# The measurement's first three quarters in the program of the last superposition, and the columns of half two kept on chip

### What does this kernel compute?

```python
f = jnp.cos(phase) * strength[..., None]          # phase between the parts i and j
sup_r = jnp.einsum('bijd,bjd->bd', f, R)          # the superposition
sup_i = jnp.einsum('bijd,bjd->bd', f, I)
norm = jnp.sqrt(jnp.sum(sup_r ** 2 + sup_i ** 2, axis=-1, keepdims=True) + 1e-08)
mr = sup_r @ meas_Mr.T - sup_i @ meas_Mi.T        # the measurement (after division by norm)
mi = sup_r @ meas_Mi.T + sup_i @ meas_Mr.T
amp = jnp.sqrt(mr ** 2 + mi ** 2)
z = gelu(_ln(amp @ post_W.T + post_b, post_g, post_be))
h = jnp.maximum(jnp.concatenate([z, r_x], axis=1) @ W_top1 + b_top1, 0.0)
y = jnp.maximum(h @ W_top2 + b_top2, 0.0) @ W_top3
```

### What does the change do?

The program `measurement` is gone. Its work stands at the end of `attend_and_project`: the weights are copied to a scratch tensor early, loaded and split under the last pieces of the superposition, and quarter 0, 1 and 2 are multiplied between the transposes of the last tiles. Their squares, sums, roots and splits are dealt out to fixed pieces (`OUT_TURNS`, `AMP_TURNS`) on ScalarE and VectorE; the sums and roots lie in two PSUM banks and a quarter's four are rooted and split at once. Quarter 3 follows the last transposes. The four tiles of half two stay on chip instead of the last two, and the four of half one are loaded back from HBM. The weights and constants of `top` are loaded, and its weights split, in the same program. Of the 32 pieces of half one, 22 instead of 24 now lie under the output projection of half two, and 10 instead of 8 under its plane products.

```diff
...
-    KEPT = TILES - 2
-    EARLY = 3
+    KEPT = BT
+    SHARES = (3, 3, 3, 3, 3, 3, 2, 2), (2, 1, 1, 2, 1, 1, 1, 1)
+    QUARTER = N512 // 2
+    QUARTERS = TILES * P // QUARTER
+    SPLIT_AT, NEGATE_AT = 33, 37
+    OUT_TURNS = [(0, 0, 40), (0, 1, 41), (0, 2, 43), (0, 3, 44), (1, 0, 46), (1, 1, 48), (1, 2, 49), (1, 3, 50),
+                 (2, 0, 54), (2, 1, 55), (2, 2, 57), (2, 3, 58)]
+    AMP_TURNS = [(0, 45), (1, 51), (2, 60)]
...
+        def quarter_cols(q):
+            if q < 2:
+                return (wo_high, wo_low)[q][:].rearrange("p e k f -> p (e k f)").rearrange("p (x k f) -> p x k f", x=2, f=QUARTER)
+            return late_cols_2[:] if q == 2 else late_cols
+
+        def out_sq(q):
+            return out_sq_0[:] if q < 2 else spare[:, 3 * QUARTER * KB:4 * QUARTER * KB].rearrange(
+                "p (s a f) -> p s a f", s=2, a=2)
+
+        def kept_cols(t):
+            return quarter_cols(t // 2)[:, :, :, t % 2 * P:(t % 2 + 1) * P]
...
+                if n == MODS - 1 and 6 <= U < 6 + ENC:
+                    sp.dma_start(wm_scr[U - 6], w_meas[:, U - 6]).then_inc(meas_copied, 16)
...
-            for v in range(HALF_U + SLOTS, SUPS):
-                load_z(v)
-                if v == HALF_U + SLOTS:
+            sp.wait_ge(meas_copied, 16 * ENC)
+            for e in range(ENC):
+                sp.wait_ge(z_part, part_of(PAIRS - 3, 2, 1) if e == 0 else part_of(PAIRS - 1, 0, 1))
+                sp.dma_start(meas_low[e].bitcast(F32), wm_scr[e]).then_inc(meas_ld[e], 16)
+            load_z(HALF_U + SLOTS)
+            for q in range(2):
+                if q == 0:
                     sp.wait_ge(a_low_done, PLANES * PAIRS)
                     sp.wait_ge(z_part, part_of(PAIRS - 1, PLANES - 1, 1))
-                    sp.dma_start(spare[:, 0:2 * HALF_ROWS], w_meas.rearrange("p e k f -> p (e k f)")).then_inc(meas_ld, 16)
-            sp.wait_ge(meas_ld, 16)
+                else:
+                    load_z(HALF_U + SLOTS + 1)
+                    for slot in range(3):
+                        sp.wait_ge(z_stored[slot], stores_until(2 * PAIRS - 1, slot))
+                sp.wait_ge(stored, 64 * (q + 1))
+                for x in range(2):
+                    sp.dma_start(quarter_cols(q)[:, x].bitcast(F32), sup_scr[:, x, :, q * QUARTER:(q + 1) * QUARTER]
+                                 ).then_inc(sup_ld[q], 16)
+            for v in range(HALF_U + SLOTS + 2, SUPS):
+                load_z(v)
+            sp.wait_ge(out_done, 2 * KB)
+            for i, w in enumerate(top_weights):
+                sp.dma_start(top_raw[i], w).then_inc(top_raw_ld[i], 16)
+            sp.wait_ge(unit_done, SUPS)
+            sp.dma_start(h1x[:], h1x_scr.rearrange("h p m b -> p h m b")).then_inc(top_ld, 16)
+            sp.dma_start(bp_rows[:], b_post.partition_broadcast(P)).then_inc(top_ld, 16)
+            sp.wait_ge(top_ld, 16 * (len(top_consts) + 2))
...
+            def meas_split(e):
+                act.wait_ge(meas_ld[e], 16)
+                act.wait_ge(z_part, part_of(PAIRS - 1, e, 1))
+                nc.scalar.copy(meas_high[e], meas_low[e].bitcast(F32)).then_inc(meas_high_done, 1)
+
+            def meas_negate():
+                act.wait_ge(z_part, part_of(PAIRS - 1, 2, 1))
+                act.wait_ge(meas_high_done, ENC)
+                nc.scalar.mul(meas_high[2], meas_high[1].bitcast(F32), -1.0).then_inc(neg_done, 1)
+                act.wait_ge(meas_low_done, ENC)
+                nc.scalar.mul(meas_low[2], meas_low[1].bitcast(F32), -1.0).then_inc(neg_done, 1)
+
+            def out_squares(q, m):
+                i = q * KB + m
+                act.wait_ge(out_done, i + 1)
+                if i >= 2:
+                    act.wait_ge(amp_summed, i - 1)
+                if i == 0:
+                    act.wait_ge(stored, 32 * KEPT)
+                nc.scalar.activation(out_sq(q)[:, i % 2], banks[:, i % 2 * 2:i % 2 * 2 + 2, 0:QUARTER], ACT.Square
+                                     ).then_inc(out_squared, 1)
+
+            def amplitudes(q):
+                both_banks = banks[:, 4:6].rearrange("p a f -> p (a f)")
+                act.wait_ge(amp_summed, KB * (q + 1))
+                nc.scalar.activation(both_banks, both_banks, ACT.Sqrt).then_inc(amp_rooted, 1)
+                act.wait_ge(amp_rooted, q + 1)
+                nc.scalar.copy(amp[q][:, 0], both_banks.rearrange("p (k f) -> p k f", k=KB)).then_inc(amp_high_done, 1)
+
+            def measured(i):
+                for q, m, at in OUT_TURNS:
+                    if at == i:
+                        out_squares(q, m)
+                for q, at in AMP_TURNS:
+                    if at == i:
+                        amplitudes(q)
+
+            def top_split():
+                act.wait_ge(unit_done, SUPS)
+                for i in range(3):
+                    n = top_weights[i].shape[2]
+                    act.wait_ge(top_raw_ld[i], 16)
+                    nc.scalar.copy(top_high[:, i, :, 0:n], top_raw[i]).then_inc(top_high_done, 1)
...
+            turn_high(HALF_H + 1)
             inverse(1)
             pair_squares(0)
             for h in range(HALF_H, HSTEPS):
-                i = EARLY * (h - HALF_H)
+                own_pieces = shares(0, h - HALF_H)
                 if h > HALF_H:
                     evict_a(h, 0)
-                piece(i)
+                piece(own_pieces[0])
                 if h > HALF_H:
                     evict_a(h, 1)
-                if h + 1 < HSTEPS:
-                    turn_high(h + 1)
-                piece(i + 1)
+                    if h + 1 < HSTEPS:
+                        turn_high(h + 1)
+                piece(own_pieces[1])
                 evict_a(h, 2)
-                piece(i + 2)
+                for i in own_pieces[2:]:
+                    piece(i)
...
             for i in range(4 * HALF_U, 4 * SUPS):
                 piece(i)
+                if i == SPLIT_AT:
+                    meas_split(0)
+                    meas_split(1)
+                elif i == NEGATE_AT:
+                    meas_negate()
+                measured(i)
             lengths(TILES - 1)
             columns(TILES - 1)
+            top_split()
+            for m in range(KB):
+                out_squares(QUARTERS - 1, m)
+            amplitudes(QUARTERS - 1)
...
+
+            def meas_split(e):
+                dve.wait_ge(meas_high_done, e + 1)
+                nc.vector.tensor_tensor(meas_low[e], meas_low[e].bitcast(F32), meas_high[e].bitcast(F32), ALU.subtract
+                                        ).then_inc(meas_low_done, 1)
+
+            def out_sums(q, m):
+                i = q * KB + m
+                dve.wait_ge(out_squared, i + 1)
+                if m == 0 and q:
+                    dve.wait_ge(amp_low_done, q)
+                elif m == 0:
+                    dve.wait_ge(z_part, part_of(PAIRS - 1, PLANES - 1, 1))
+                nc.vector.tensor_tensor(banks[:, 4 + m // 2, m % 2 * QUARTER:(m % 2 + 1) * QUARTER],
+                                        out_sq(q)[:, i % 2, 0], out_sq(q)[:, i % 2, 1], ALU.add).then_inc(amp_summed, 1)
+
+            def amplitudes_low(q):
+                dve.wait_ge(amp_high_done, q + 1)
+                nc.vector.tensor_tensor(amp[q][:, 1],
+                                        banks[:, 4:6].rearrange("p a f -> p (a f)").rearrange("p (k f) -> p k f", k=KB),
+                                        amp[q][:, 0].bitcast(F32), ALU.subtract).then_inc(amp_low_done, 1)
+
+            def measured(i):
+                for q, at in AMP_TURNS:
+                    if at + 1 == i:
+                        amplitudes_low(q)
+                for q, m, at in OUT_TURNS:
+                    if at == i:
+                        out_sums(q, m)
+
+            def top_split():
+                for i in range(3):
+                    n = top_weights[i].shape[2]
+                    dve.wait_ge(top_high_done, i + 1)
+                    nc.vector.tensor_tensor(top_low[:, i, :, 0:n], top_raw[i], top_high[:, i, :, 0:n].bitcast(F32),
+                                            ALU.subtract).then_inc(top_low_done, 1)
...
             for i in range(4 * HALF_U, 4 * SUPS):
                 piece(i)
+                if i == SPLIT_AT:
+                    meas_split(0)
+                elif i == SPLIT_AT + 1:
+                    meas_split(1)
+                measured(i)
             columns_low(TILES - 1)
+            top_split()
+            for m in range(KB):
+                out_sums(QUARTERS - 1, m)
+            amplitudes_low(QUARTERS - 1)
...
+            def measure(q, m):
+                i = q * KB + m
+                if i >= 2:
+                    pe.wait_ge(out_squared, i - 1)
+                if q < 2:
+                    pe.wait_ge(sup_ld[q], 32)
+                elif m == 0:
+                    pe.wait_ge(low_done, 4 * q + 4)
+                columns = quarter_cols(q)
+                part = slice(m * P, (m + 1) * P)
```

(219 more changed lines are left out.)

### Where does the old version spend its time?

One profiled execution on the slowest core, in us unless ns is written; L12 is line 12 of the kernel. 1 busy time (PEld: TensorE's weight loads), 2 busy tenths in 40 slices (PEclk: granted clock), 3 DMA queues, 4 the chain that ended last, 5 costly groups with the idle time before them and its releaser, 6 DMA issues. The chain is left out here.

```text
span 3068.0 us, 34157 instructions
## 1 busy us (share of the span) xinstructions
PE 2755.0 (90%) x13272; PEld 2311.8 (75%) x13272; DVE 1741.7 (57%) x1717; ACT 1271.7 (41%) x2204; POOL 505.4 (16%) x259
## 2 busy tenths in 40 slices
PE   8999999999799999999969999999799878940488
PEld 6878888788688788887858887888688666830386
DVE  3352233522334422344226898999967799879625
ACT  2132221322212322123222777877764577545421
POOL 4000000000000000000011676777632100000000
PEclk9999999999899999999989999999899988975699
DMA  5324433244433343333444655555457546632300
GB/s 181 96 90 137 151 124 96 90 137 151 158 97 96 131 143 131 97 96 129 142 144 121 182 164 166 146 154 158 162 216 274 178 165 216 237 115 90 130 11 22
DMA packets 263481, 423.92 MB, mean 138 GB/s; under 512 B 12233, under 2 KB 195321, under 8 KB 252306
## 3 DMA queue, kind: packets, MB, share of 16 engines
q1 hardware_dynamic: 220258, 339.17, 34.6%
q10 hardware_dynamic: 41872, 82.32, 7.5%
q0 software_dynamic: 1184, 0.18, 0.1%
HBM read 320.96 MB, written 104.86 MB: 139 GB/s over the span
## 5 line engine op out<-in xcount | busy, mean ns | idle before, releaser
L271 DVE TENSOR_TENSOR enc_w_low<-enc_raw,enc_w_high 128x1024 fp32r<-128x1024 f32 x272 | 332.9, 1224 | 954.3 <-ACT enc_w_high L179 954.3
L179 ACT CAST enc_w_high<-enc_raw 128x1024 fp32r<-128x1024 f32 x272 | 286.1, 1052 | 1120.9 <-PE enc_banks L24 1120.8
L22 PE MATMUL enc_banks<-enc_w_high,enc_x_high 128*128 128x512 f32 x1024 | 400.5, 391 | 28.0 <-DVE enc_w_low L271 28.0
L22 PE MATMUL enc_banks<-enc_h_high,enc_w_high 128*128 128x512 f32 x1024 | 400.4, 391 | 8.8 <-DVE enc_h_low L343 8.8
L23 PE MATMUL enc_banks<-enc_w_low,enc_x_high 128*128 128x512 f32 x1024 | 400.2, 391 | 0.0
L24 PE MATMUL enc_banks<-enc_h_high,enc_w_low 128*128 128x512 f32 x1024 | 400.2, 391 | 0.0
L24 PE MATMUL enc_banks<-enc_w_high,enc_x_low 128*128 128x512 f32 x1024 | 400.1, 391 | 0.0
L23 PE MATMUL enc_banks<-enc_h_low,enc_w_high 128*128 128x512 f32 x1024 | 399.8, 390 | 0.0
L900 ACT ACTIVATE att_pv<-att_v,att_wts 128x128 f32<-128x128 f32 x976 | 292.8, 399 | 0.7 <-POOL att_wv_low L1221 0.7
L1221 POOL TENSOR_TENSOR att_wv_low<-att_w_raw,att_wv_high 128x256 fp32r<-128x256 f32 x16 | 18.4, 1159 | 1542.9 <-ACT att_wv_high L849 1542.8
L22 PEld LDWEIGHTS enc_banks<-enc_w_high,enc_x_high 128*128 128x128 f32 x1024 | 193.3, 189 | 68.3 <-DVE enc_w_low L271 28.5
(11 more groups left out here) (241 smaller groups left out, 5197.0 us busy)
## 6 DMA issues: line engine op xcount, KB each, us to landing
enc_raw<-w_enc SPq DMA_DIRECT2D x256, 512.0 KB, 3.5
rows<-s_scratch SPq DMA_DIRECT2D x64, 1024.0 KB, 6.0
s_scratch<-enc_h_rows ACTq DMA_DIRECT2D x32, 1024.0 KB, 4.9
o_scratch<-att_pv ACTq DMA_DIRECT2D x64, 256.0 KB, 3.6
rows<-o_scratch SPq DMA_DIRECT2D x16, 1024.0 KB, 5.8
pos_z<-z_scratch SPq DMA_DIRECT2D x16, 1024.0 KB, 6.5
enc_raw<-x_st SPq DMA_DIRECT2D x16, 512.0 KB, 4.5
enc_raw<-w_top1x SPq DMA_DIRECT2D x16, 512.0 KB, 3.5
```

The lines of the kernel that those rows point to most:

```text
L22: pe.matmul(out, w_high, x_high, start=first, stop=False)
L179: nc.scalar.copy(w_high[:, ring], raw[:, slot(n)]).then_inc(high_done, 1)
L271: nc.vector.tensor_tensor(w_low[:, ring], raw[:, slot(n)], w_high[:, ring].bitcast(F32), ALU.subtract).then_inc(low_done, 1)
```

### How fast was the old version?

| | us |
|---|---|
| median of three runs | 3068.68 (3068.4 to 3069.36) |
| the profiled execution, its time | 3070.21 |
| the profiled execution, its span | 3068.0 |
| TensorE busy in the span | 2755.0 (90%) |
| VectorE busy | 1741.7 (57%) |
| ScalarE busy | 1271.7 (41%) |
| mean granted TensorE clock | 0.949 of full |

### What did the forecast say?

Behind the last plane products VectorE, then TensorE's measurement, was taken to bound the kernel: 3068.7 - 68 - 10.3 - 8 + 13.4 + 7.7 = 3003.5 us, put at 3000 with the weights' split; no range, slower case 3140 us.

### Did it help?

The edit saved 1.5% of the run time.

The kernel after the change takes 3020.68 us (3020.65 to 3020.98), 0.9845 of before with an interval of 0.9831 to 0.9858. That is 48 us less; 68.7 were forecast.

The account below looks back on a forecast made before the run.

Parts of the forecast that it names:

- The main cause: Under the last superposition, where VectorE sets the pace: three measurement quarters on TensorE leave the path, 3 x 22.7 = 68 us saved.
- The constants loaded ahead: At the last program: its constants are loaded ahead, removing the 10.3 us wait for the bias rows.
- what the overlap costs the superposition: In the superposition's stretch: 13.4 us added on VectorE and 7.7 us on ScalarE.
- added work on VectorE: In the superposition's stretch: two weight splits of 2.3, twelve sums of 0.43, three splits of 1.2 us; 13.4 us added.
- table changes on ScalarE: In the superposition's stretch: six function-table changes of 1.28 us for three roots between the reciprocal roots, 7.7 us added.
- The gain in the second output projection: Two of 24 pieces move from beside that projection to under the plane products: 5.6 us each, 8 of 11 us won.
- The way to slower: Under the superposition: TensorE at half clock, measurements and transposes waiting in order, quarters end to end; 3140 us, held unlikely.
- the split of the weights: Splitting the measurement's weights also goes off the path; with it the sum of 3003.5 us was put at 3000.

### Why was the prediction right in its way and too large in size?

The forecast was 3000 us, 68.7 less than before; the kernel after takes 3020.68, 48 less.

**The main cause was forecast rightly.** The kernel is faster because three quarters of the measurement run on TensorE while VectorE does the last superposition, instead of behind it. With all four quarters put back behind the last tile, and everything else of the change kept, it took 3060.05 us against 3020.68: the overlap is worth 39.4 of the 48 us. Seen by stages, what follows the superposition fell from 103.3 to 33.7 us, 69.6 less, where 3 x 22.7 = 68 were forecast from 169 matmuls in 20 us. In the kernel after the last quarter shows the same pace, 168 matmuls in 20 us at the full granted clock.

**The constants loaded ahead were sized rightly.** Forecast was the 10.3 us wait for the bias rows; the last layers took 74.4 instead of 83.8 us, 9.4 less, and no wait for a constant is left. They took 74.4 us also with the quarters put back, so this gain does not hang on the overlap. The forecast named the constants alone, but the change also moves the split of these layers' weights ahead. Before, VectorE ended that split at 2991.8 us, and TensorE's wait for the bias rows ended at 2992.3; the two moves were not run apart.

**The term that was too small is what the overlap costs the superposition.** The forecast was 13.4 us of added work on VectorE and 7.7 us of table changes on ScalarE, 21.1 in all. The stretch grew by 31.7, from 161.2 to 192.9. The added work was right, 12.4 us in the windows. Nearly all of the rest is 19.1 us in which VectorE stood before a sum of two squares, because ScalarE had no products to square, because TensorE had not yet made them. TensorE was not short of time. It sat idle for 41.3 us before the transposes of tile 4. For the last 16 us of that time the weights were split and the first quarter's columns loaded (they landed at about 2765.7 us), but the first measurement stood behind those transposes in its program. At 2783.8 us it began; VectorE had reached its sum at 2785.7 and waited until 2791.2. With the order of TensorE's work alone changed, two measurements ahead of the transposes of tile 4, two more ahead of those of tile 5 and one ahead of those of tile 6, the kernel took 3004.41 us, 16 less: the stretch took 176.4 us, 16.5 less, with the same work on VectorE (163.8 against 164.2 us) and 2.8 us of waits for sums. The first measurement then began 47.8 us into the stretch, as soon as its columns had landed, instead of 66.0.

The Trainium skill says of TensorE that "The MATMULs themselves stay in program order" ("TensorE: Matmul & The Clock Gate", "Step-by-step: what each phase is for"). The trace agrees: the measurement's first matmul, whose columns had landed at about 2765.7, starts at 2783.83, behind the transposes that start at 2782.21 after 41.3 us of idle time.

**The table changes were a term that should not have stood in the sum.** It was 7.7 us for six changes. Five of 1.283 us lie in the stretch, but with the square in place of those roots, and no table change left there, the stretch took 194.5 us against 192.9 and the kernel 3019.49 against 3020.68, differences that can't be told; the waits for sums took 20.7 us against 19.1. With the better order of TensorE's work, too, where the changes remain, VectorE's waits in the stretch name none that they caused: 12.6 us idle against 9.4 before, of which the sums are 2.8. An engine busy 111 of 193 us had room for them. The Trainium skill puts a switch of tables at about 1283 ns for the load and 1380 ns for a drain, 2.66 us together ("ScalarE: Activation LUTs", "What ACT_TABLE_LOAD costs"). The trace shows the load alone: the instruction before it ends at 2814.74, it starts at 2814.76, and the root at 2816.05, 1.29 us later. So the measured 1.28 us count here.

**The gain in the second output projection was nearly of the size forecast, but not for the reason given.** Forecast were 8 us from two pieces moved out of a stage in which VectorE is busy 153 of 160 us. That stage with the plane products fell from 288.6 to 282.5 us, 6.1 less. With the pieces dealt out as before it took 284.1, so they are worth about 2: a quarter of the forecast. VectorE remained busy 151.8 of 160 us after the change. The other 4.5 us come from other edits of that stage. TensorE's first long wait there, 19.89 us for the split of the second block of rows, fell to 16.16 us with the pieces dealt out either way, 3.7 of the 4.5 us. That the earlier split does this is read from the trace and was not run alone. That the sum came near 8 us is luck.

**The way to slower did not come, and half of it was real.** It was that TensorE would stay at half clock and that each measurement and the transposes behind it would wait for each other. The prediction held it unlikely because a busy TensorE gets the full clock. The traces bear this out: the granted clock was 0.50 from 2742 to 2782 us, where TensorE ran nothing, and 1.00 from 2787.0 to 2802.0, where the measurements follow one another without a gap; the mean over the stretch was 0.71. The waiting in order, however, was there, with 19 us instead of the 136 us that this way put down for it.

**Ahead of the change the profiled execution was 4.3 us late.** The second output projection began at 2435.4 instead of 2431.1 us. The kernels of the experiments, with the same work up to there, began it between 2430.8 and 2436.7 us; so this is read as spread between executions and not as an effect of the change. It hides 4.3 us of the gain in the profile.

So the difference is accounted for. The forecast was 68.7 us less and the profiled span fell by 49.1, 19.6 short: 10.6 us in the superposition's stretch (31.7 against 21.1), 1.9 in the projection's stage (6.1 against 8), 1.9 behind the superposition (69.6 against 68 and 3.5 for the split of the weights), 0.9 in the last layers (9.4 against 10.3), and the spread of 4.3. In the superposition's stretch two errors partly cancel: 19.4 us of added idle time were missing from the sum, and 7.7 us of table changes stood in it that cost nothing.

### What carries over to other kernels?

When work is laid under a stretch that another engine bounds, add up the busy times, but then also go through the in-order queue of the engine that receives it: what each new item stands behind, and whether the bounding engine reaches its use before it is made. Here the busy times left room for everything, and still 19 us were given back in waits; moving five items forward in that queue brought 16 of them back. A cost on an engine with slack belongs in the sum only if the bounding engine's waits name it.

### What was not expected of the hardware?

The table changes in the midst of ScalarE's chain, 1.28 us each, left no mark on a stretch in which VectorE waits for ScalarE for 26.6 us (19.1 for squares, 5.0 and 2.5 for others).

And the TensorE clock under the superposition was but a small handicap. Its mean of 0.68 from 2760 to 2800 us mixes two levels: 0.50 while TensorE runs nothing, and in the first 1.4 us of the measurement (from 2783.8 us), and 1.00 from 2787.0 us on. The first measurement of 48 matmuls took 6.7 us to its square (2783.83 to 2790.54), and the next two squares came 5.76 us apart (2796.30, 2802.06), the pace that the measurement had as a program of its own (5.75 us between its last two sums, 2976.82 and 2982.57).
